# Mixture of experts: fixed tiles for the first 128 tokens of each expert, and rows of four tiles moved by TensorE

## What was changed

The first 128 tokens of each expert get a fixed tile, numbered as the expert; what goes beyond lands in three further tiles, whose experts are computed. The tiles are worked in the order 0 to 3, 8 to 10, 4 to 7. The rows of tiles 0 and 1 are brought in, already transposed, by a matmul of the normed rows with a 0/1 matrix made on VectorE from the ranks. The rows of tiles 6 and 7 are brought back to the tokens by matmuls with such a matrix, transposed; their places in DRAM are zeroed ahead, and the gather reads zeros there. The other seven tiles go in, and the other nine go out, through DRAM as before. Weights of tiles 0 to 3 are loaded at the start of the block. Transposes stand between the products of the tiles; loops over tiles on VectorE and ScalarE are unrolled. The tables and small buffers of the block are allocated after the cross-attention and not ahead of it. The core of the diff:

```diff
-TILES = TOK // P + E - 1
+SPILL = TOK // P - 1
+TILES = E + SPILL
+ORDER = (0, 1, 2, 3, *range(E, TILES), 4, 5, 6, 7)
+AHEAD = 2
+BACK = 2
...
+            back = t["y_slots"][(E - BACK) * P:E * P, :].rearrange("(t p) c -> p t c", p=P)
+            sp.dma_start(back, zeros[:].unsqueeze(1).to_broadcast([P, BACK, C])).then_inc(t["s_zero"], 16)
...
+        yp = [ps(f"y_bank{i}", [P, 2, C])[:, 0, :] for i in range(2)]
+        fin = [hp[i // 2][:, 4 * (i % 2):4 * (i % 2) + 2, :].rearrange("p f n -> p (f n)") for i in range(TT)]
...
+        STORED = TILES - BACK
+        PAIRS = [ORDER[n:n + 2] for n in range(AHEAD, TILES, 2)]
 
         def expert_of(eng, tile):
-            return eng.value_load(expert_i[0:1, bass.ds(tile, 1)], min_val=0, max_val=E - 1)
+            return tile if tile < E else eng.value_load(expert_i[0:1, tile - E:tile - E + 1], min_val=0, max_val=E - 1)
...
             for i in range(2):
-                eng.wait_ge(s_yo[i], 16 * ((TILES + 1 - i) // 2))
+                eng.wait_ge(s_yo[i], 16 * ((STORED + 1 - i) // 2))
...
+            def load_w1(n):
+                tile = ORDER[n]
+                if tile >= E:
+                    sp.wait_ge(s_te, 1)
                 e = expert_of(sp, tile)
-                sp.dma_start(w1[s][:], t["w1_in"][bass.ds(e, 1), :, :].rearrange("o (k p) n -> p (o k) n", p=P)).then_inc(s_w1[s], 16)
...
+            for n in range(W1_BUFS):
+                load_w1(n)
 
             sp.wait_ge(s_sc, 16 * TT)
             slot_rows = slots.rearrange("(t p) c -> p t c", p=P)
-            sp.dma_start(xs[:, 0:FIRST_TILES, :], slot_rows[:, 0:FIRST_TILES, :]).then_inc(s_xs[0], 16)
-            load_w1(1)
-            sp.dma_start(xs[:, FIRST_TILES:TILES, :], slot_rows[:, FIRST_TILES:TILES, :]).then_inc(s_xs[1], 16)
-            for tile in range(2, W1_BUFS):
-                load_w1(tile)
-            for tile in range(TILES):
-                if tile + W1_BUFS < TILES:
-
-                    sp.wait_ge(s_h, tile + 1)
-                    load_w1(tile + W1_BUFS)
-                store(tile % 2, tile)
+            for i, own in enumerate((slice(AHEAD, 4), slice(4, TILES))):
+                sp.dma_start(xs[:, own, :], slot_rows[:, own, :]).then_inc(s_xs[i], 16)
+            for n in range(TILES):
+                if n + W1_BUFS < TILES:
+
+                    sp.wait_ge(s_h, n + 1)
+                    load_w1(n + W1_BUFS)
+                if n < STORED:
+
+                    sp.wait_ge(s_ys, n + 1)
+                    sp.dma_start(y_slots[ORDER[n] * P:(ORDER[n] + 1) * P, :], ys[n % 2][:]).then_inc(s_yo[n % 2], 16)
...
+            st.link(v.tensor_copy(rank[:], ranks))
+
+            def tile_onehot(dst, e):
+
+                for i in range(TT):
+                    ins = v.tensor_scalar(dst[:, i, :], cst["iota"], rank[:, i, e:e + 1], chosen[:, i, e:e + 1],
+                                          ALU.is_equal, ALU.mult)
+                return ins
+
+            for e in range(AHEAD):
+                tile_onehot(onehot[:, :, e, :], e).then_inc(s_oh, 1)
...
+            st.link(v.scalar_tensor_tensor(out=lift[:], in0=start[:], scalar=float(P), in1=cst["lift"], op0=ALU.mult, op1=ALU.add))
+
+            st.link(v.tensor_scalar(far[:], rank[:], float(P), None, ALU.is_ge))
+            st.link(v.tensor_tensor(far[:], far[:], lift[:].unsqueeze(1).to_broadcast([P, TT, E]), ALU.mult))
+            st.link(v.tensor_tensor(place[:], rank[:], cst["base"].unsqueeze(1).to_broadcast([P, TT, E]), ALU.add))
+            st.link(v.tensor_tensor(place[:], place[:], far[:], ALU.add))
...
+            for b in range(BACK):
+                tile_onehot(backhot[:, :, b, :], E - BACK + b).then_inc(s_bh, 1)
...
+            def copy_back(b):
+
+                dve.wait_ge(s_bt, b + 1)
+                v.tensor_copy(backT[:, b, :], bank[(len(PAIRS) + b) % 2][:, :]).then_inc(s_bc, 1)
...
+            for n in range(TILES):
+                tile_rows(n)
+                if n < len(PAIRS):
+                    copy_rows(n)
+                elif n - len(PAIRS) < BACK:
+                    copy_back(n - len(PAIRS))
 
             for i in range(TT):
 
                 dve.wait_ge(s_yg[i], 16)
                 v.scalar_tensor_tensor(out=x2[:, i, :], in0=yg[:, i, :], scalar=gate[:, i:i + 1], in1=x2[:, i, :],
+                                       op0=ALU.mult, op1=ALU.add).then_inc(s_fg, 1)
+            for i in range(TT):
+
+                dve.wait_ge(s_fg, i + 1)
+                dve.wait_ge(s_fin, i + 1)
+                v.scalar_tensor_tensor(out=x2[:, i, :], in0=fin[i], scalar=gate[:, i:i + 1], in1=x2[:, i, :],
                                        op0=ALU.mult, op1=ALU.add).then_inc(s_f, 1)
...
+            for e in range(AHEAD):
+
+                act.wait_ge(s_at, e + 1)
+                act.activation(xsT[:, e, :, :].rearrange("p k n -> p (k n)"), yp[e], ACT.Copy).then_inc(s_ac, 1)
...
+            def ahead_rows(e):
+
+                pe.wait_ge(s_oh, e + 1)
+                for k in range(KT):
+                    for i in range(TT):
+                        mm = pe.matmul(yp[e][:, k * P:(k + 1) * P], xn[:, i, k * P:(k + 1) * P],
+                                       onehot[:, i, e, :], start=(i == 0), stop=(i == TT - 1))
+                mm.then_inc(s_at, 1)
+
+            def transpose_rows(n):
+
+                if n == 0:
+                    pe.wait_ge(s_xs[0], 16)
+                if n == 1:
+                    pe.wait_ge(s_slot, 1)
+                    pe.wait_ge(s_xs[1], 16)
+                if n >= 2:
+                    pe.wait_ge(s_st_c, n - 1)
+                for i, tile in enumerate(PAIRS[n]):
+                    for k in range(KT):
+                        mm = pe.transpose(bank[n % 2][:, (i * KT + k) * P:(i * KT + k + 1) * P],
+                                          xs[:, tile, k * P:(k + 1) * P], ident[:, :])
+                mm.then_inc(s_st_t, 1)
+
+            def transpose_back(b):
+
+                pe.wait_ge(s_bh, b + 1)
+                pe.wait_ge(s_st_c, len(PAIRS) + b - 1)
+                for i in range(TT):
+                    mm = pe.transpose(bank[(len(PAIRS) + b) % 2][:, i * P:(i + 1) * P], backhot[:, i, b, :], ident[:, :])
+                mm.then_inc(s_bt, 1)
...
+                if n < AHEAD:
+                    pe.wait_ge(s_ac, n + 1)
+                else:
+                    pe.wait_ge(s_st_c, (n - AHEAD) // 2 + 1)
...
+            def back_rows(b):
+                n = STORED + b
+
+                pe.wait_ge(s_bc, b + 1)
+                pe.wait_ge(s_ys, n + 1)
+                for i in range(TT):
+                    mm = pe.matmul(fin[i], backT[:, b, i * P:(i + 1) * P], ys[n % 2][:], start=(b == 0), stop=(b == BACK - 1))
+                    if b == BACK - 1:
+                        mm.then_inc(s_fin, 1)
+
+            for e in range(AHEAD):
+                ahead_rows(e)
 
             pe.wait_ge(t["s_fw"], 16 * t["n_fw"])
-            hidden(0, 0)
-
-            pe.wait_ge(s_xs[1], 16)
-            transpose_rows(range(FIRST_TILES // 2, (TILES + 1) // 2))
-            hidden(1, 1)
-
-            pe.wait_ge(s_st_c, (TILES + 1) // 2)
-            for tile in range(TILES):
-                rows(tile % 2, tile)
-                if tile + 2 < TILES:
-                    hidden(tile % 2, tile + 2)
+            hidden(0)
+            hidden(1)
+            rows(0)
+            transpose_rows(0)
+            rows(1)
+            hidden(2)
+            hidden(3)
+            for n in range(2, TILES):
+                if n - 1 < len(PAIRS):
+                    transpose_rows(n - 1)
+                elif n - 1 - len(PAIRS) < BACK:
+                    transpose_back(n - 1 - len(PAIRS))
+                rows(n)
+                if n + 2 < TILES:
+                    hidden(n + 2)
+            for b in range(BACK):
+                back_rows(b)
```

More of the change, by code:

```diff
@@ L841, in _ @@
                          zeros[:].unsqueeze(1).to_broadcast([P, TILES, C])).then_inc(t["s_zero"], 16)
+            back = t["y_slots"][(E - BACK) * P:E * P, :].rearrange("(t p) c -> p t c", p=P)
+            sp.dma_start(back, zeros[:].unsqueeze(1).to_broadcast([P, BACK, C])).then_inc(t["s_zero"], 16)
             sp.wait_ge(t["s_fw"], 16 * t["n_fw"])
-            sp.wait_ge(t["s_zero"], 16)
+            sp.wait_ge(t["s_zero"], 32)
             sp.wait_ge(s_wo, HG * 16)
@@ L1240, in expert_layer @@
         x2, ident, w2, b1, b2, rw, rb, cst = (t[n] for n in ("x1", "ident", "w2", "b1", "b2", "rw", "rb", "cst"))
-        slots, y_slots = t["slots"], nc.dram_tensor("y_slots", [TILES * P, C], F32).ap()
+        slots, y_slots = t["slots"], t["y_slots"]
         mv = t["mv"]
@@ L1257, in expert_layer @@
         onesb = sb("onesb", [P, P], BF16)
-        over = sb("over", [P, E, TT])
+        over = sb("over", [P, E, SPILL])
+        rank = sb("rank", [P, TT, E])
+        far = sb("far", [P, TT, E])
+        lift = sb("lift", [P, E])
+        onehot = sb("onehot", [P, TT, AHEAD, P])
```

(129 more changed lines are left out.)

6 lines of the change are left out of this document (removed).

## What the kernel has to compute

```python
logits = jnp.einsum('bsd,de->bse', x.astype(jnp.float32), router_W) + router_b
probs = jax.nn.softmax(logits, axis=-1)
top1 = jnp.argmax(probs, axis=-1)
mask = jax.nn.one_hot(top1, N_EXPERTS, dtype=x.dtype)
gates = mask * probs.astype(x.dtype)
h = jax.nn.relu(jnp.einsum('bsd,edf->besf', x, W1) + b1[:, None, :])
y = jnp.einsum('besf,efd->besd', h, W2) + b2[:, None, :]
out = jnp.einsum('bse,besd->bsd', gates, y)
```

## Baseline

| | |
|---|---|
| median of three runs | 708.7 us (705.95 to 709.68) |
| the profiled execution | 703.56 us |
| its span | 701.8 us |
| TensorE matmul busy | 641.2 us (91%) |
| VectorE busy | 476.3 us (68%) |
| ScalarE busy | 383.9 us (55%) |
| mean granted clock of TensorE | 0.968 |

### Profiler output for the unedited kernel

One profiled execution on the slowest core, in us unless ns is written; L12 is line 12 of the kernel. 1 busy time (PEld: TensorE's weight loads), 2 busy tenths in 40 slices (PEclk: granted clock), 3 DMA queues, 4 the chain that ended last, 5 costly groups with the idle time before them and its releaser, 6 DMA issues. The chain is left out here.

```text
span 701.8 us, 15754 instructions
## 1 busy us (share of the span) xinstructions
PE 641.2 (91%) x6372; PEld 400.5 (57%) x6372; DVE 476.3 (68%) x816; ACT 383.9 (55%) x541; POOL 28.8 (4%) x41
## 2 busy tenths in 40 slices
PE   6999999999999999999999999996998984499993
PEld 4655444555555555555555555443566763499992
DVE  2858889988999999999999999203535874010001
ACT  3343333357776776777777777894067751033230
POOL 2000000000000000000000000000530001000002
PEclk9999999999999999999999999999899996599997
DMA  6677777657342342344333320000890000844402
GB/s 205 175 202 218 198 190 201 163 144 190 71 103 64 85 94 64 85 92 82 68 96 82 64 47 2 2 2 2 284 336 23 1 1 14 300 171 170 166 21 76
DMA packets 58052, 79.87 MB, mean 114 GB/s; under 512 B 8440, under 2 KB 40184, under 8 KB 57976
## 3 DMA queue, kind: packets, MB, share of 16 engines
q1 hardware_dynamic: 57472, 77.71, 41.2%
q0 software_dynamic: 512, 1.18, 0.5%
HBM read 61.57 MB, written 17.30 MB: 112 GB/s over the span
## 5 line engine op out<-in xcount | busy, mean ns | idle before, releaser
L447 DVE TENSOR_REDUCE wq<-bank 128x1 f32<-128x512 f32 x464 | 289.8, 683 | 13.3 <-PE bank L576 12.2
L401 ACT ACTIVATE probs<-score_b 128x1024 f32<-128x1024 f32 x128 | 131.0, 1024 | 73.6 <-PE score_b L680 72.6
L688 PE MATMUL bank<-probs,values 128*17 128x256 f32 x2048 | 135.7, 382 | 0.0
L401 ACT ACTIVATE probs<-score_a 128x1024 f32<-128x1024 f32 x128 | 130.4, 1019 | 0.9 <-PE score_a L680 0.8
L576 PE MATMUL bank<-kst,qst 64*128 64x512 bf16 x336 | 97.2, 384 | 5.2 <-DMA kst<-k_parts 3.4
L688 PEld LDWEIGHTS bank<-probs,values 128*17 128x17 f32 x2048 | 47.6, 97 | 53.4 <-issue 27.8
L680 PE MATMUL score_a<-qst,kst 64*128 64x256 bf16 (+1 forms) x768 | 73.9, 270 | 1.1 <-ACT values L376 0.6
L619 PE MATMUL bank<-probs,wk 128*128 128x512 f32 x128 | 63.1, 626 | 5.5 <-DMA bk<-in_L_xattn_bk 5.5
L630 PE MATMUL score_a<-wv,probs 128*128 128x256 f32 x256 | 63.3, 395 | 0.0
L1473 ACT ACTIVATE hT<-h_bank,b 128x128 f32<-128x128 f32 x88 | 23.9, 382 | 71.2 <-PE h_bank L1533 71.2
L680 PE MATMUL score_b<-qst,kst 34*128 34x256 bf16 (+1 forms) x768 | 60.0, 271 | 1.4 <-ACT probs L401 0.8
(11 more groups left out here) (196 smaller groups left out, 671.8 us busy)
## 6 DMA issues: line engine op xcount, KB each, us to landing
w<-in_L_ffn_W SPq DMA_DIRECT2D x19, 1024.0 KB, 6.4
k_parts<-parts SPq DMA_DIRECT2D x32, 384.0 KB, 5.0
kst<-k_parts SPq DMA_DIRECT2D x64, 192.0 KB, 3.6
probs<-in_ctx SPq DMA_DIRECT2D x16, 512.0 KB, 4.6
kst<-k_parts SPq DMA_DIRECT2D x64, 128.0 KB, 3.9
kst<-k_parts SPq DMA_DIRECT2D x64, 64.0 KB, 3.6
slots<-zeros SPq DMA_DIRECT2D x1, 1408.0 KB, 9.6
y_slots<-ys SPq DMA_DIRECT2D x11, 128.0 KB, 1.7
```

The lines of the kernel that those rows point to most:

```text
L401: act.activation(probs[r][:].rearrange("p h n -> p (h n)"), scores[u % 2], ACT.Exp).then_inc(s_ex, 1)
L447: v.reduce_max(maxes[:, k, c:c + 1], job_bank(job), AXX).then_inc(s_jd, 1)
L688: mm = pe.matmul(acc[32 * j:32 * j + D + 1, :], values[:, i // GROUPS * UNITS + u, i % GROUPS * HG + j, :], probs[u % len(probs)][:, j, :] ...
```

## Expected

After the ranks, a DRAM round trip of the rows, then TensorE, was taken to bound the old kernel. Gains of 9.6 us (front) and 6.0 us (end), 15.6 off 708.7, gave 693, stated as 694 us for small waits; range 689 to 700.

## On the chip

Run time went down by 2.2%.

| | before | after |
|---|---|---|
| median, 10 runs each, same chip | 709.15 us (705.95 to 712.14) | 694.02 us (689.0 to 697.35) |
| the profiled execution | 703.56 us | 692.4 us |
| its span | 701.8 us | 690.7 us |
| TensorE matmul busy | 641.2 us (91%) | 651.4 us (94%) |
| VectorE busy | 476.3 us (68%) | 483.9 us (70%) |

The ratio of the times is 0.9784, with a 95% interval of 0.9756 to 0.9812: 15.3 us less, between 13.3 and 17.3.

A forecast was written before the change was run, and what follows sets the result against it.

The forecast's parts named there:

- The end: After the last row product: two back products and one addition, 4.1 us, in place of 10.1 us; gain 6.0 us.
- The front: From ranks to last row product: 0/1 products bring in the first two tiles, full clock follows; gain 9.6 us.
- What was left without a price: At the block's first tiles: the first weights no longer wait for the routing; no size given.
- The clock's 3 us: First hidden product: 6.60 us at granted clock 0.50 before, others 3.57 us; full clock taken from 599.2.
- The reload in between: Between first and later tiles: scatter and reload come some 3 us later, near 607, first needed at about 610.
- The other side: First tiles: TensorE stays at 1.2 GHz, transposes wait for VectorE's copies; over 19 us cost, 713 us; slower 0.03.

## Review

### Why the prediction was right, and where its terms were off

**The outcome.** Forecast were 694 us and a range of 689 to 700; measured were 694.02. The main cause is that the kernel no longer waits for rows to travel through DRAM at the two ends of the expert block: the first two tiles' rows come from 0/1 products on TensorE, and the last two return by such products. With only the way in put back through DRAM the kernel took 7.9 us more than the changed one (its expert block 8.6 us more, 1.0 of it ahead of the point where the tokens' ranks are ready), with only the way out put back 5.9 us more (block 5.4), with both put back 11.5 us more (block 13.9), which leaves 3.8 of the gain of 15.3 us. Each of these timed differences is uncertain by about 3.5 us (an estimate from the intervals of the ratios). The way in pays that much only together with early weights, see below.

**The end: right.** The forecast was that the store and gather of the other nine tiles finish under the last products, and that 4.1 us of back products and additions replace 10.1 us, a gain of 6.0 (its own terms, two back products of 1.7 us and an addition of 0.48, add up to 3.9). From the last row product to the end of the last addition it took 688.37 - 684.33 = 4.0 us, and to the end of the span 6.4 us against 12.2, a gain of 5.8. The path was the forecast one: the 16 records of the back products ran from 684.2 to 687.8, and the last addition of 0.48 us started at 687.89. The last gather was issued at 680.15, and VectorE added the gathered rows from 684.71 on, while TensorE was at the back products.

**The front: right in kind, too small by 1.3 us.** The forecast let the 0/1 products that bring in the rows end 7.8 us after the ranks and the last row product end 9.6 us sooner. Measured from the ranks, the last row product ended 87.3 us after them, before 98.2, a gain of 10.9, made of 7.6 us (the first hidden product starts 7.2 and not 14.8 us after the ranks), 3.0 us (the first two hidden products take 7.15 and not 10.17) and 0.3 us of transposes. The first hidden product starts 0.6 us sooner than forecast, as the clock had already risen during the 0/1 products (0.58 in the stretch of 600 to 603 us, 1.00 in the next), which took 5.76 and not 6.6 us. Another 0.6 us is rounding: the forecast's own terms end at 679.4, and it took 680. The remaining 0.6 us of the block's 17.3 is the product that gives the router's scores, ahead of the ranks, 2.99 us in place of 3.60 in this one execution, at 0.71 of the clock; other executions of the same code show 3.59.

**What was left without a price.** The forecast said that the first weights no longer wait for the routing, and put no figure to it. The statement held, and the front hangs on it. With these loads held back until the routing was done, all else as in the changed kernel, the time rose by 7.7 us, the stretch behind the ranks by 6.3 us: TensorE idled 4.4 us for weights and then ran the first two hidden products partly at the low clock, 9.0 us in place of 7.15. Neither the early weights nor the rows by 0/1 products bring the front's gain alone. From the ranks to the end of the last row product the changed kernel takes 87.3 us and the kernel before 98.2; with late weights it is 93.6 (a gain of 4.6), with the rows through DRAM 94.9 (3.3), with both as changed the gain is 10.9. By themselves, without any 0/1 product, the fixed tiles, the early weights and the interleaved transposes brought 3.8 us (1.2 to 6.5).

**The clock's 3 us.** The forecast took the hidden product's 6.60 us at a granted clock of 0.50 against 3.57 at 1.00 as time to be had. In the changed kernel it was, but not alone. With 44 matmuls whose output is not read put into the old kernel to keep TensorE busy the clock stood at 1.00 and that product took 3.84 us, and the time did not fall (ratio 1.0035): TensorE then idled 3.1 us for the rows of the later tiles, which were being loaded behind weights. With those rows loaded ahead of the weights as well, 3.3 us came off. The changed kernel removes both at once: its four first weight loads are issued from 8.8 us ahead of the ranks on, where the old kernel issued the first 3.7, the second 11.4 and the other two from 13.0 us after them. The Trainium skill, page "TensorE: Matmul & The Clock Gate", section "HAM oscillation — how this bites in real kernels", describes how waits for DMA between groups of matmuls send the clock down again. The traces agree: after 4.4 us without weights the clock fell from 1.00 to 0.50, after 3.1 us without rows to 0.54.

**The reload in between: right, with about the room forecast.** The rows scattered and loaded back were expected near 607 and needed near 610, which is 15.6 and 18.4 us after the ranks. On the changed kernel's time axis the ranks are ready at 597.03; the first reload was issued at 608.61 and landed 3.6 us later, 15.2 us after the ranks, and its rows were first used 17.8 us after them, at 614.8, without a wait. The scatters took a median of 2.4 us to land with the weights in already; in the old kernel the last one took 4.2 us with a weight load beside it. The Trainium skill, page "DMA: Bandwidth & Descriptors", section "Issuing engines are not separate DMA queues", says that transfers of all issuing engines run on the same 16 DMA engines and interleave; the traces agree, since the scatter is issued by GpSimd and the weights by SyncE.

**The other side** (low clock through the first tiles, and transposes waiting for VectorE) did not come: the clock was at 1.00 from 603 us on, ahead of the first hidden product at 604.2, and the chain shows the four transposes of each pair at 0.44 us with a product right behind, 2.9 us in all.

### What to carry to other kernels

When a gather or scatter through DRAM stands at the start or the end of a pipeline, only the first and last tiles need pay for it, as here; moving just their rows by 0/1 matmuls cost a few us of TensorE (5.8 us for two tiles in, 3.5 us for two tiles out) and hid the round trip of all the others. Price what else must have arrived by the new, earlier start: here the weights, whose late loading cost 7.7 us. A loss seen in a trace (a slow clock, 3 us) is time to be had only if nothing else ends at the same moment; take it away by itself to see.

### What the runs showed that was not expected

The granted clock of an earlier stage differs between executions of the same program: 0.88 and 0.97 over the same 100 us of the attention stage, and the expert block then starts at 588.3 or 582.1 us. What sets it is open. Over the eight profiled executions it started between 579.4 and 590.5, a spread as large as most effects studied here, while the row products' stretch repeated to 0.1 us. So the parts of one stage, from its own start, tell more than spans. Even there the clock plays in: 0.6 us of the block's 17.3 is such a part, and the same 32 records of the 0/1 products took 5.76, 5.23 and 5.83 us in three kernels.

Four weight loads of 1 MB, issued together at 602.05 in the changed kernel with its weights held back, let the first hidden product start only 6.0 us later. The windows show 380 to 418 GB/s meanwhile, at which 1 MB alone would take some 2.6 us (an estimate from that rate); the time of a load issued with others behind it did not follow from the rate alone.
